# A graph-attention and mixture-of-experts block on one core: reordered ScalarE and VectorE queues, two weight chunks converted in quarters, b2 loaded late

## The chip, the core and the metric

The kernel runs on one core of one Trainium2 chip. The metric is device microseconds (us) of one execution. In what follows PE is TensorE, DVE is VectorE, ACT is ScalarE, POOL is GpSimd and SP is SyncE; the weights come in over SP's DMA queue.

## The reference, cut to what matters

Everything is float32, with 96 tokens of width 1024. `LN` is a layer norm over the width without weights.

```python
h = LN(x)
q = h @ wq.T + bq;  k = h @ wk.T + bk;  v = h @ wv.T + bv
q2 = heads(q @ wiq.T + biq); k2 = heads(k @ wik.T + bik); v2 = heads(v @ wiv.T + biv)   # 16 heads of 64
attn = softmax(q2 @ k2.T / 8 + mask(src, dst, edge_type))          # mask from 1536 edges
x = x + (attn @ v2) @ wo.T + bo
h = LN(x)
logits = h @ Wr + br                     # 8 experts, the two largest are kept, softmax over them
gate = softmax(where(logits >= second_largest, logits, -inf))
x = x + sum_e gate[e] * (gelu(h @ W1[e] + b1[e]) @ W2[e] + b2[e])
```

## The kernel before, in words

There are nine matrices of 4 MB. Each is cut into four chunks of 1 MB, so 36 chunks, numbered 0 to 35 in the order of the list `ORDER`. SP issues one DMA per chunk into a ring of ten slots (`ring`, line 317); chunk c goes into the slot of chunk c - 10 and is issued only when that one has been read.

Chunks come in two kinds. Most are the stationary operand of float32 matmuls, and PE reads them from the ring as they are (line 772; 64 matmul records a chunk). The twelve chunks of V (4, 8, 12, 16), of the inner V (20 to 23) and of W2 (32 to 35) are the moving operand. ACT first writes a rounded copy `w_hi` (`split_hi`, line 394) and DVE the remainder `w_lo = ring - w_hi` (`split_lo`, line 597); PE then runs three matmuls per 128 rows (`split_chunk`, lines 835 to 837, twelve a chunk). There are four buffers of `w_hi` and `w_lo`. Chunks 4 and 8 (`EARLY`) are converted in two halves, `early_split_hi` and `early_split_lo`, so that PE can begin on the first half.

Each engine has one instruction stream, written out by hand, and takes it in order; semaphores join them. The streams' parts that matter here are these.

- PE: chunk 16, the first half of the scores (`all_scores(0)`), chunk 17, the transposes of V's second half (`values_transposed(1)`, line 890), chunks 18 and 19, chunk 20, the second half of the scores, chunk 21, transposes of the probabilities, chunk 22, `attend(0)`, chunk 23, transposes, chunk 24, `attend(1)`, chunks 25 to 27 (the output projection wo), sums for the second layer norm between the four column blocks of chunk 27 (`x1_mean`), chunks 28 to 31 (W1), 32 to 35 (W2).
- ACT around V's second half: `split_hi` of 12, 16, 20, 21, then `value_rows(1)` (line 403, V's rows out of PSUM, which `values_transposed(1)` waits for), `softmax_exp(0)` and `(1)`, `value_hi(1)`, `split_hi` of 22 and 23, and so on.
- DVE there: `split_lo(20)`, `scores(0)`, `scores(1)`, `split_lo(21)`, `normalise(0)`, `normalise(1)`, `value_tiles(1)`, `value_lo(1)` (which chunk 20's matmuls wait for), `split_lo(22)`, ...
- DVE later: `split_lo(32)`, `split_lo(33)`, then four `residual` additions (line 681), which make `x1 = x + attention` out of chunks 26 and 27, and which `x1_mean` on PE waits for; then `x1c = x1 - mean` (line 691), the sum of its squares over tiles (line 694, after ACT's Square of line 476), which one matmul of PE (line 1001) waits for after chunk 28.
- b2 (8 x 1024) is loaded three times into 24 rows by three DMAs on ACT's queue (line 440). ACT rounds it (line 452), DVE makes the remainder in the stack (line 646), and PE uses it at line 1027, just before W2.

Of the kernel before, what the change touches and what calls it, by code (L numbers as in the profile page):

```python
# [5 lines left out]
ALU = mybir.AluOpType  # L6
ACT = mybir.ActivationFunctionType
F32 = mybir.dt.float32
# [13 lines left out]
EXPERTS = 8  # L22
# [9 lines left out]
PER = 2  # L32
HALF = D // 2
KG = KT // 2
# [10 lines left out]
SPLIT = [c for c in range(CHUNKS) if ORDER[c][0] in NATURAL]  # L45
# [3 lines left out]
EARLY = (4, 8)  # L49
STACK = 3 * EXPERTS  # L50
STACK_ROWS = slice(96, 96 + STACK)
# [9 lines left out]
def gnn_ffn_kernel(nc, xT, x, weights, cols, edge_cols, edge_rows, type_weights, bo, b1, br, b2, out):  # L61
    ctx = ExitStack()
    with ctx:
# [237 lines left out]
        def parts_of(c):  # L301
            return SPLIT.index(c) % PARTS

        def landed(engine, c):
            engine.wait_ge(w_landed[c % RING], 16 * (c // RING + 1))

# [74 lines left out]
        @block.scalar  # L381
        def _(act):
            act.dma_start(x_sb[:, SUM_TILES:KT, :], xT[:, SUM_TILES:KT, :]).then_inc(x_rest_landed, 16)

            act.wait_ge(centered, 4)
            act.activation(sq[:, :, :], xc[:, :, :], ACT.Square).then_inc(squared, 1)
            act.copy(x_hi[:, :, :], xc[:, :, :]).then_inc(x_hi_done, 1)

            def split_hi(c):
                landed(act, c)  # L390
                if SPLIT.index(c) >= PARTS:

                    act.wait_ge(chunk_done, SPLIT[SPLIT.index(c) - PARTS] + 1)
                act.copy(w_hi[:, parts_of(c)], ring[:, c % RING]).then_inc(hi_done, 1)  # L394

            def early_split_hi(c):
                landed(act, c)
                act.copy(w_hi[:, parts_of(c), 0:PER], ring[:, c % RING, 0:PER]).then_inc(early_hi, 1)  # L398
                act.copy(w_hi[:, parts_of(c), PER:], ring[:, c % RING, PER:]).then_inc(hi_done, 1)

            def value_rows(h):
                act.wait_ge(chunk_done, last_chunk_of(WV, h) + 1)
                act.activation(cut(nat, h), stat[0:N, :], ACT.Copy, scale=rstd_n[:, 0:1]).then_inc(v_nat, 1)

            def value_hi(i):
                act.wait_ge(v_ready, i + 1)
                act.copy(quad(v_hi, i), quad(v, i)).then_inc(v_hi_done, 1)

            def softmax_exp(g):
                act.wait_ge(prob_ready, g + 1)  # L410
                for i in range(4):
                    last = act.activation(prob[0:N, g, i], prob[0:N, g, i], ACT.Exp, bias=smax[:, g, i:i + 1],  # L412
                                          accum_out=ssum[:, g, i:i + 1])
                last.then_inc(exped, 1)

            def probT_copy(g):
                act.wait_ge(probT_done, g + 1)
                act.copy(probT[0:N, g], aux[g][0:N, 0:4 * N].rearrange("p (h n) -> p h n", h=4)).then_inc(probT_out, 1)

            def v2n_copy(h):  # L420
                act.wait_ge(chunk_done, last_chunk_of(WIV, h) + 1)
                act.copy(v2n[:, 8 * h:8 * h + 8], iv_bank[h][0:N, :].rearrange("p (h d) -> p h d", h=8))\
                    .then_inc(v2n_out, 1)

            def gelu(h):
                act.wait_ge(hid_ready, h + 1)
                for e in range(KG * h, KG * (h + 1)):
                    last = act.activation(hid[:, e], hid[:, e], ACT.Gelu, bias=late_cols[:, 1, e:e + 1])
                last.then_inc(gelu_done, 1)

            def hidden_hi(h):
                act.wait_ge(weighed, h + 1)
                act.copy(quad(h_hi, h), quad(hid, h)).then_inc(hid_hi, 1)

            early_split_hi(4)
            for i in range(3):
                act.wait_ge(keys_done, i + 1)
                act.copy(keys[:, 512 * i:512 * (i + 1)], aux[i][:, :]).then_inc(keys_out, 1)
            for group in range(3):
                act.dma_start(b2_all[STACK_ROWS.start + EXPERTS * group:STACK_ROWS.start + EXPERTS * (group + 1), :], b2)\  # L440
                    .then_inc(b2_landed, 16)
            early_split_hi(8)
            act.wait_ge(rstd_n_ready, 1)
            value_rows(0)
            act.wait_ge(tw_landed, 16)
            act.activation(tw[:, 1, :], tw[:, 0, :], ACT.Abs).then_inc(act_step, 1)
            act.wait_ge(act_step, 1)
            act.activation(tw[:, 2, :], tw[:, 1, :], ACT.Exp, scale=-1.0).then_inc(act_step, 1)
            act.wait_ge(act_step, 2)
            act.activation(tw[:, 3, :], tw[:, 2, :], ACT.Ln, bias=1.0).then_inc(tw_ready, 1)  # L450
            act.wait_ge(b2_landed, 48)
            act.copy(b2_stack, b2_sb).then_inc(b2_hi, 1)
            act.dma_start(br_sb[:, :], br.to_broadcast([N, EXPERTS])).then_inc(small_landed, 16)
            value_hi(0)
            split_hi(12)
            split_hi(16)
            split_hi(20)
            split_hi(21)
            value_rows(1)
            softmax_exp(0)  # L460
            softmax_exp(1)
            value_hi(1)
            split_hi(22)
            split_hi(23)
            softmax_exp(2)
            probT_copy(0)
            probT_copy(1)
            v2n_copy(0)
            softmax_exp(3)
            probT_copy(2)  # L470
            probT_copy(3)
            v2n_copy(1)
            split_hi(32)
            split_hi(33)
            act.wait_ge(x1_centered, 4)
            act.activation(x1_sq[:, :, :], x1c[:, :, :], ACT.Square).then_inc(x1_squared, 1)
            split_hi(34)
            act.wait_ge(logits_ready, 1)
            act.activation(gate[:, :], logit[:, :], ACT.Exp, bias=ntop[:, :]).then_inc(gate_exped, 1)
            act.activation(ntop[:, :], ntop[:, :], ACT.Gelu)  # L480
            act.wait_ge(gateT_done, 1)
            act.copy(gateT, aux[2][STACK_ROWS, 0:N]).then_inc(gateT_out, 1)
            gelu(0)
            hidden_hi(0)
            split_hi(35)
            gelu(1)
            hidden_hi(1)

        @block.vector
        def _(dve):  # L490
# [107 lines left out]
                                  ALU.subtract).then_inc(lo_done, 1)  # L598

            def early_split_lo(c):  # L600
                for made, done, part_ in ((early_hi, early_lo, slice(0, PER)), (hi_done, lo_done, slice(PER, KG))):
                    dve.wait_ge(made, (EARLY if made is early_hi else SPLIT).index(c) + 1)
                    dve.tensor_tensor(w_lo[:, parts_of(c), part_], ring[:, c % RING, part_],  # L603
                                      w_hi[:, parts_of(c), part_].bitcast(F32), ALU.subtract).then_inc(done, 1)

            def value_tiles(i):
                dve.wait_ge(vT_done, i + 1)
# [19 lines left out]
            for i in range(2):  # L627
# [13 lines left out]
            dve.tensor_tensor(x_sb[:, :, :], x_sb[:, :, :], column(late_cols[:, 0, :], KT), ALU.add).then_inc(xb_ready, 1)  # L641
            evacuate(5)
            value_tiles(0)
            dve.wait_ge(low_rows_ready, 1)
            dve.wait_ge(b2_hi, 1)
            dve.scalar_tensor_tensor(b2_stack, b2_stack.bitcast(F32), low_rows[STACK_ROWS, :], b2_sb,
                                     ALU.mult, ALU.add).then_inc(b2_split, 1)
            evacuate(6)
            value_lo(0)
            split_lo(12)  # L650
# [3 lines left out]
            evacuate(9)  # L654
            split_lo(16)
            evacuate(10)
            split_lo(20)
            scores(0)
            scores(1)
            evacuate(11)  # L660
            split_lo(21)
            normalise(0)
            normalise(1)
            evacuate(12)
            value_tiles(1)
            value_lo(1)
            evacuate(13)
            split_lo(22)
            scores(2)
            scores(3)  # L670
# [2 lines left out]
            normalise(3)  # L673
            attention_sum(0)
            attention_sum(1)
            split_lo(32)
            split_lo(33)

            def residual(done, count, first, end, from_):
                dve.wait_ge(done, count)  # L680
# [9 lines left out]
            for i in range(4):  # L690
                dve.tensor_tensor(pair_of(x1c, i), pair_of(x1, i), of_token(stat[:, 0:N], PER), ALU.subtract)\
                    .then_inc(x1_centered, 1)
            dve.wait_ge(x1_squared, 1)
            dve.tensor_reduce(part[:, 0], x1_sq[:, :, :].rearrange("p t n -> p n t"), axis=AX_X, op=ALU.add)\
                .then_inc(x1_sums, 1)
# [72 lines left out]
        def _(pe):  # L768
# [53 lines left out]

            def split_chunk(c, hi, lo, to, first=0, end=HALF):
                m, kg, h = chunk_of(c)
                if c in EARLY:
                    pe.wait_ge(early_lo, EARLY.index(c) + 1)
                else:
                    pe.wait_ge(lo_done, SPLIT.index(c) + 1)
                out_ = to[0:N, first:end]
                for i in range(KG):  # L830
                    kt = KG * kg + i
                    if c in EARLY and i == PER:
                        pe.wait_ge(lo_done, SPLIT.index(c) + 1)
                    w_h, w_l = w_hi[:, parts_of(c), i, first:end], w_lo[:, parts_of(c), i, first:end]
                    nc.tensor.matmul(out_, hi[:, kt], w_h, start=(m != W2 and kt == 0), stop=False)  # L835
                    nc.tensor.matmul(out_, hi[:, kt], w_l, start=False, stop=False)  # L836
# [247 lines left out]
```

## Time and profile before

| | |
|---|---|
| median of three runs | 133.56 us (133.34 to 133.6) |
| the profiled execution's own time | 133.89 us |
| its span, first to last instruction | 132.1 us |
| PE busy | 120.9 us, 92% of the span |
| DVE busy | 73.6 us, 56% |
| ACT busy | 48.2 us, 36% |
| DMA | 39.00 MB, at 402 to 429 GB/s in most slices of the span until 89 us |

The span is what the rows of the trace are measured on; what lies around it, 1.8 us, is taken as unchanged. A start in the trace is counted from the span's start.

### The profile page before, as it was taken

To read this page: it belongs to the slowest core of one execution; us is meant where nothing else is said; L and a number is where in the kernel's file an instruction comes from. 1 tells how busy PE (TensorE), PEld (TensorE's weight loads), DVE (VectorE), ACT (ScalarE), POOL (GpSimd) and SP (SyncE) were. 2 spreads that over 40 slices of the span, in tenths; PEclk is the share of its full clock that TensorE was granted. 3 is DMA by queue.
4 is the path that set the end of the run, shared out by engine and by line. 5 is a ranking of instruction groups with operands and counts; after the bars stand their busy time and mean duration, and the time that the engine had idled before them with its cause. 6 is when DMAs were issued, how large, how long until landed. Compare 5 with 4: busy or idle time off the path is not lost.

```text
span 132.1 us, 4254 instructions
## 1 busy us (share of the span) xinstructions
PE 120.9 (92%) x1920; PEld 102.9 (78%) x1920; DVE 73.6 (56%) x152; ACT 48.2 (36%) x83; POOL 17.2 (13%) x46
## 2 busy tenths in 40 slices
PE   6899987999999999998495999999959999999992
PEld 2489955898799889867394676799958999868881
DVE  0554939946357941803996797201873639667031
ACT  3040055005385005007985748044600713491000
POOL 7205079960000000000000000000000010000000
PEclk9999999999999999999999999999999999999999
DMA  4999999999999999999999999999930000000012
GB/s 129 401 419 423 414 429 415 274 404 420 412 424 410 422 419 417 424 417 419 419 424 414 419 424 419 419 419 315 350 151 5 5 0 5 0 0 5 0 37 82
DMA packets 6421, 39.00 MB, mean 295 GB/s; under 512 B 1210, under 2 KB 1674, under 8 KB 1796
## 3 DMA queue, kind: packets, MB, share of 16 engines
q1 hardware_dynamic: 6100, 38.49, 72.3%
q8 instruction: 15, 0.25, 0.7%
q10 hardware_dynamic: 304, 0.25, 0.7%
q14 instruction: 2, 0.02, 0.0%
HBM read 38.34 MB, written 0.39 MB: 293 GB/s over the span
## 4 chain that ended last, share of the span: by engine, by line
PE 42%; DMA 34%; DVE 13%; ACT 4%; SPq 3%; issue 2%; DVEq 0%
DMA ring<-weights 34%; PE acc L772 19%; DVE w_lo L597 5%; ACT w_hi L394 3%; PE stat L835 3%; PE aux L835 2%; PE aux L837 2%; PE stat L837 2%; PE aux L836 2%; PE stat L836 2%; DVE smax L585 2%; DVE prob L581 2%; PE stat L772 1%; SPq L317 1%; PE aux L984 1%
## 5 line engine op out<-in xcount | busy, mean ns | idle before, releaser
L772 PE MATMUL acc<-k,ring 128*64 128x96 f32 x704 | 30.8, 247 | 0.0
L772 PEld LDWEIGHTS acc<-k,ring 128*64 128x64 f32 x704 | 29.5, 137 | 1.2 <-issue 0.8
L597 DVE TENSOR_TENSOR w_lo<-ring,w_hi 128x2048 fp32r<-128x2048 f32 x10 | 22.9, 2287 | 9.1 <-ACT w_hi L394 9.1
L394 ACT CAST w_hi<-ring 128x2048 fp32r<-128x2048 f32 x10 | 18.9, 1899 | 20.6 <-DMA ring<-weights 20.6
L772 PE MATMUL acc<-q,ring 128*64 128x96 f32 x512 | 22.6, 247 | 0.0
L772 PEld LDWEIGHTS acc<-q,ring 128*64 128x64 f32 x512 | 21.5, 137 | 1.1 <-issue 0.8
L772 PE MATMUL acc<-xc,ring 128*64 128x96 f32 x256 | 11.4, 247 | 0.7 <-DVE xc L505 0.6
L374 POOL TENSOR_SCALAR hot<-scratch,ecol_f,code 128x96 bf16<-128x96 f32 x12 | 11.4, 967 | 3.7 <-DVE code L541 3.7
L772 PEld LDWEIGHTS acc<-xc,ring 128*64 128x64 f32 x256 | 10.7, 137 | 1.4 <-DMA ring<-weights 1.4
L379 POOL TENSOR_TENSOR rstd_n<-rscr_n,mhalf 96x1 f32<-96x1 f32 x1 | 0.6, 569 | 77.9 <-DVE rscr_n L697 77.9
L398 ACT CAST w_hi<-ring 128x1024 fp32r<-128x1024 f32 x2 | 2.1, 1046 | 17.6 <-DMA ring<-weights 17.6
L533 DVE TENSOR_TENSOR k<-acc,cols_sb 128x192 f32<-128x192 f32 (+1 forms) x6 | 2.5, 422 | 10.0 <-PE acc L772 10.0
L835 PE MATMUL stat<-w_hi,h_hi 128*96 128x512 f32 x16 | 6.6, 412 | 1.4 <-DVE w_lo L603 1.4
L412 ACT ACTIVATE prob<-prob,smax 96x96 f32<-96x96 f32 x16 | 5.8, 365 | 2.3 <-DVE smax L586 2.3
L603 DVE TENSOR_TENSOR w_lo<-ring,w_hi 128x1024 fp32r<-128x1024 f32 x4 | 4.9, 1264 | 3.1 <-ACT w_hi L398 3.1
L837 PE MATMUL stat<-w_hi,h_lo 128*96 128x512 f32 x16 | 6.3, 394 | 0.0
L836 PE MATMUL stat<-w_lo,h_hi 128*96 128x512 f32 x16 | 6.3, 392 | 0.0
L835 PE MATMUL aux<-w_hi,h_hi 128*96 128x512 f32 (+1 forms) x16 | 5.5, 343 | 0.0
L837 PE MATMUL aux<-w_hi,h_lo 128*96 128x512 f32 (+1 forms) x16 | 5.4, 337 | 0.0
L836 PE MATMUL aux<-w_lo,h_hi 128*96 128x512 f32 (+1 forms) x16 | 5.4, 336 | 0.0
L835 PEld LDWEIGHTS stat<-w_hi,h_hi 128*96 128x96 f32 x16 | 2.6, 161 | 3.1 <-issue 1.9
L618 DVE TENSOR_TENSOR k<-aux,cols_sb 128x384 f32<-128x384 f32 x2 | 1.1, 558 | 6.9 <-PE aux L943 6.9
(178 smaller groups left out, 172.2 us busy)
## 6 DMA issues: line engine op xcount, KB each, us to landing
ring<-weights SPq DMA_DIRECT2D x36, 1024.0 KB, 17.4
x_sb<-xT SPq DMA_DIRECT2D x1, 240.0 KB, 3.0
out<-v2n_all SPq DMA_DIRECT2D x1, 192.0 KB, 2.1
out<-v2n_all SPq DMA_DIRECT2D x2, 96.0 KB, 1.7
x_sb<-xT ACTq DMA_DIRECT2D x1, 144.0 KB, 3.2
b_all<-b ACTq DMA_DIRECT2D x3, 32.0 KB
cols_sb<-cols SPq DMA_DIRECT2D x1, 56.0 KB, 7.4
ecol<-edge_cols SPq DMA_DIRECT2D x1, 18.0 KB, 8.5
```

The lines of the kernel that those rows point to most:

```text
L374: last = pool.tensor_scalar(dst_hot[:, c], iota_f[:, :], ecol_f[:, 1, c:c + 1], code[:, c:c + 1], ALU.is_equal, ALU.mult)
L394: act.copy(w_hi[:, parts_of(c)], ring[:, c % RING]).then_inc(hi_done, 1)
L412: last = act.activation(prob[0:N, g, i], prob[0:N, g, i], ACT.Exp, bias=smax[:, g, i:i + 1], accum_out=ssum[:, g, i:i + 1])
L533: dve.tensor_tensor(to, from_, b, ALU.add).then_inc(evac, 1)
L581: dve.scalar_tensor_tensor(s, aux[g][0:N, 0:4 * N].rearrange("p (h n) -> p h n", h=4), SCALE, mask[:, :].unsqueeze(1).to_broadcast([N, 4, ...
L585: then(dve.tensor_reduce(smax[:, g], s, axis=AX_X, op=ALU.max))
L597: dve.tensor_tensor(w_lo[:, parts_of(c)], ring[:, c % RING], w_hi[:, parts_of(c)].bitcast(F32), ALU.subtract).then_inc(lo_done, 1)
L603: dve.tensor_tensor(w_lo[:, parts_of(c), part_], ring[:, c % RING, part_], w_hi[:, parts_of(c), part_].bitcast(F32), ALU.subtract).then_in ...
L772: last = nc.tensor.matmul(to[j:j + STRIP, first:first + N], w[:, j:j + STRIP], rhs, start=start, stop=stop)
L835: nc.tensor.matmul(out_, hi[:, kt], w_h, start=(m != W2 and kt == 0), stop=False)
L836: nc.tensor.matmul(out_, hi[:, kt], w_l, start=False, stop=False)
L837: last = nc.tensor.matmul(out_, lo[:, kt], w_h, start=False, stop=(kt == KT - 1))
```

## The change

- Chunks 4 and 8 are converted and consumed in four quarters in place of two halves.
- ACT takes `value_rows(1)` ahead of `split_hi(20)`, then `softmax_exp(0)`, `value_hi(1)`, `softmax_exp(1)`, and only then `split_hi(21)`.
- DVE takes `scores(0)` and `scores(1)` ahead of `split_lo(20)`; `value_tiles(1)` and `value_lo(1)` come around `split_lo(20)`, ahead of both `normalise`, and `split_lo(21)` behind them.
- `split_lo(33)` moves behind the residuals and the four subtractions of line 691.
- The three loads of b2 are issued after `v2n_copy(0)` and no longer ahead of `early_split_hi(8)`; its rounding on ACT moves to just ahead of `split_hi(32)`, its remainder on DVE to just ahead of `split_lo(32)`.

```diff
+        def early_count(c, i):
+            return (KG - 1) * EARLY.index(c) + i + 1
...
             def early_split_hi(c):
                 landed(act, c)
-                act.copy(w_hi[:, parts_of(c), 0:PER], ring[:, c % RING, 0:PER]).then_inc(early_hi, 1)
-                act.copy(w_hi[:, parts_of(c), PER:], ring[:, c % RING, PER:]).then_inc(hi_done, 1)
+                for i in range(KG):
+                    act.copy(w_hi[:, parts_of(c), i], ring[:, c % RING, i])\
+                        .then_inc(hi_done if i == KG - 1 else early_hi, 1)
...
-            for group in range(3):
-                act.dma_start(b2_all[STACK_ROWS.start + EXPERTS * group:STACK_ROWS.start + EXPERTS * (group + 1), :], b2)\
-                    .then_inc(b2_landed, 16)
             early_split_hi(8)
...
-            act.wait_ge(b2_landed, 48)
-            act.copy(b2_stack, b2_sb).then_inc(b2_hi, 1)
...
             split_hi(16)
+            value_rows(1)
             split_hi(20)
+            softmax_exp(0)
+            value_hi(1)
+            softmax_exp(1)
             split_hi(21)
-            value_rows(1)
-            softmax_exp(0)
-            softmax_exp(1)
-            value_hi(1)
             split_hi(22)
...
             v2n_copy(0)
+            for group in range(3):
+                act.dma_start(b2_all[STACK_ROWS.start + EXPERTS * group:STACK_ROWS.start + EXPERTS * (group + 1), :], b2)\
+                    .then_inc(b2_landed, 16)
             softmax_exp(3)
...
             v2n_copy(1)
+            act.wait_ge(b2_landed, 48)
+            act.copy(b2_stack, b2_sb).then_inc(b2_hi, 1)
             split_hi(32)
...
             def early_split_lo(c):
-                for made, done, part_ in ((early_hi, early_lo, slice(0, PER)), (hi_done, lo_done, slice(PER, KG))):
...
+                for i in range(KG):
+                    last = i == KG - 1
+                    dve.wait_ge(*((hi_done, SPLIT.index(c) + 1) if last else (early_hi, early_count(c, i))))
...
             value_tiles(0)
-            dve.wait_ge(low_rows_ready, 1)
-            dve.wait_ge(b2_hi, 1)
-            dve.scalar_tensor_tensor(b2_stack, b2_stack.bitcast(F32), low_rows[STACK_ROWS, :], b2_sb,
-                                     ALU.mult, ALU.add).then_inc(b2_split, 1)
...
-            split_lo(20)
             scores(0)
             scores(1)
             evacuate(11)
+            value_tiles(1)
+            split_lo(20)
+            value_lo(1)
+            evacuate(12)
+            normalise(0)
+            evacuate(13)
+            normalise(1)
             split_lo(21)
-            normalise(0)
-            normalise(1)
-            evacuate(12)
-            value_tiles(1)
-            value_lo(1)
-            evacuate(13)
             split_lo(22)
...
             attention_sum(1)
+            dve.wait_ge(low_rows_ready, 1)
+            dve.wait_ge(b2_hi, 1)
+            dve.scalar_tensor_tensor(b2_stack, b2_stack.bitcast(F32), low_rows[STACK_ROWS, :], b2_sb,
+                                     ALU.mult, ALU.add).then_inc(b2_split, 1)
             split_lo(32)
-            split_lo(33)
...
                 dve.tensor_tensor(pair_of(x1c, i), pair_of(x1, i), of_token(stat[:, 0:N], PER), ALU.subtract)\
                     .then_inc(x1_centered, 1)
+            split_lo(33)
...
             def split_chunk(c, hi, lo, to, first=0, end=HALF):
-                    if c in EARLY and i == PER:
-                        pe.wait_ge(lo_done, SPLIT.index(c) + 1)
+                    if c in EARLY:
+                        pe.wait_ge(*((lo_done, SPLIT.index(c) + 1) if i == KG - 1 else (early_lo, early_count(c, i))))
```

## Rows read from the trace of the kernel before

**Rows 1.** Who PE waited for, whole span: us in total, times, longest

```profile
PE aux L890 <- ACT v2n_all L403: 2.4, 1, 2.4
PE stat L835 <- DVE w_lo L603: 1.4, 1, 1.4
PE stat L835 <- DVE v_lo L613: 1.4, 1, 1.4
PE stat L772 <- DVE q L681: 1.4, 1, 1.4
```

**Rows 2.** The chain that ended last, 80 to 110 us: start, us, what

```profile
80.76 12.61 DMA ring<-weights
...
93.39 1.91 ACT w_hi L394
...
97.54 0.56 DVE q L681
...
98.15 0.88 PE stat L772 x16
```

**Rows 3.** ACT in order of time: start, us, what, idle time before it

```profile
18.09 1.05 ACT L398 CAST w_hi<-ring 128x1024 fp32r<-128x1024 f32 x1 [9.65 <-DMA ring<-weights]
...
19.27 0.85 ACTq L440 DMA_DIRECT2D b_all<-b  x2
...
37.70 1.04 ACT L452 CAST b_stack_all<-b_all 24x1024 fp32r<-24x1024 f32 x1
...
59.57 1.90 ACT L394 CAST w_hi<-ring 128x2048 fp32r<-128x2048 f32 x1 [8.03 <-DMA ring<-weights]
...
63.85 0.68 ACT L403 ACTIVATE v2n_all<-stat,rstd_n 96x512 f32<-96x512 f32 x1
64.54 1.28 ACT L412 ACT_TABLE_LOAD   x1
...
79.97 0.60 ACT L422 COPY v2n_all<-stat 96x512 f32<-96x512 f32 x1
...
90.90 1.90 ACT L394 CAST w_hi<-ring 128x2048 fp32r<-128x2048 f32 x1 [3.12 <-DMA ring<-weights]
```

**Rows 4.** DVE in order of time, the same columns

```profile
19.23 2.53 DVE L603 TENSOR_TENSOR w_lo<-ring,w_hi 128x1024 fp32r<-128x1024 f32 x2 [2.06 <-ACT w_hi L398]
...
38.94 1.28 DVE L646 SCALAR_TENSOR_TENSOR b_stack_all<-b_stack_all,low_rows,b_all 24x1024 fp32r<-24x1024 f32 x1
...
71.41 0.56 DVE L613 TENSOR_TENSOR v_lo<-xc,v_hi 128x384 fp32r<-128x384 f32 x1 [0.58 <-ACT v_hi L407]
...
95.33 2.29 DVE L597 TENSOR_TENSOR w_lo<-ring,w_hi 128x2048 fp32r<-128x2048 f32 x1 [0.20 <-ACT w_hi L394]
...
101.88 1.15 DVE L691 TENSOR_TENSOR k<-q,stat 128x192 f32<-128x192 f32 x4 [0.90 <-PE stat L772]
103.94 1.54 DVE L694 TENSOR_REDUCE part<-k 128x96 f32<-128x768 f32 x1 [0.91 <-ACT k L476]
```

**Rows 5.** DMA queues, 20 to 27 us: packets, MB, share; q10 is ACT's

```profile
q10 hardware_dynamic: 48, 0.10, 5.0%
```

**Rows 6.** Stretches: us, engines' busy, granted clock, DMA share, GB/s

```profile
23.00:26.00 3.00, 3.00 (x63) 2.62 (x63) 2.96 (x21) 0.00 (x0) 3.00 (x5) 1.00 1.04 274
27.00:37.00 10.00, 9.98 (x175) 8.63 (x173) 4.38 (x6) 3.80 (x6) 1.64 (x2) 1.00 1.01 414
```

**Rows 7.** PE in order of time: start, us, what, idle before

```profile
4.11 1.23 PE L772 MATMUL stat<-x_sb,mean_w 128*64 128x96 f32 x12
...
105.97 0.33 PE L1001 MATMUL stat<-mean_w,part 128*96 128x1 f32 x2
```

**Rows 8.** Three stretches without a matmul, columns as in rows 6

```profile
62.30:64.60 2.30, 0.00 (x0) 0.00 (x0) 2.27 (x3) 2.28 (x3) 0.00 (x0) 1.00 1.03 420
...
129.70:131.90 2.20, 0.00 (x0) 0.00 (x0) 0.36 (x1) 0.00 (x0) 0.00 (x0) 1.00 0.25 71
132.00:132.10 0.10, 0.00 (x0) 0.00 (x0) 0.00 (x0) 0.00 (x0) 0.00 (x0) 0.50 0.00 0
```

More of the change, by code:

```diff
@@ L600, in early_split_lo @@
             def early_split_lo(c):
-                for made, done, part_ in ((early_hi, early_lo, slice(0, PER)), (hi_done, lo_done, slice(PER, KG))):
-                    dve.wait_ge(made, (EARLY if made is early_hi else SPLIT).index(c) + 1)
-                    dve.tensor_tensor(w_lo[:, parts_of(c), part_], ring[:, c % RING, part_],
-                                      w_hi[:, parts_of(c), part_].bitcast(F32), ALU.subtract).then_inc(done, 1)
+                for i in range(KG):
+                    last = i == KG - 1
+                    dve.wait_ge(*((hi_done, SPLIT.index(c) + 1) if last else (early_hi, early_count(c, i))))
+                    dve.tensor_tensor(w_lo[:, parts_of(c), i], ring[:, c % RING, i],
+                                      w_hi[:, parts_of(c), i].bitcast(F32), ALU.subtract)\
+                        .then_inc(lo_done if last else early_lo, 1)
             def value_tiles(i):
@@ L824, in split_chunk @@
                 m, kg, h = chunk_of(c)
-                if c in EARLY:
-                    pe.wait_ge(early_lo, EARLY.index(c) + 1)
-                else:
+                if c not in EARLY:
                     pe.wait_ge(lo_done, SPLIT.index(c) + 1)
```

## The prediction, made before the result was known

> **What bounds the kernel now.** First the view of who PE waited for [rows 1]. PE is busy 92% of the span and waits four times: 1.4 us for chunk 4's first `w_lo`, 2.4 us for V's rows before the transposes of V's second half, 1.4 us for `v_lo` before chunk 20, 1.4 us for x1 in the middle of chunk 27. Together 6.6 us: what an order of ACT and DVE can win back at most, if nothing takes their place.
>
> Then the chain of waits [rows 2], read backwards from the last of the four. PE goes on at 98.15 once the residual (97.54) is made. That stood behind `split_lo(33)` on DVE (95.33, 2.29 us [rows 4]), that behind `split_hi(33)` (93.39), and that behind the landing of chunk 33: 80.76 + 12.61 = 93.37. So the wait for x1 is really a wait for a weight chunk of W2, which PE uses only after all of W1; its conversion merely stands in front on DVE. From landing to PE going on: 98.15 - 93.39 = 4.76 us.
>
> Then ACT in order of time [rows 3]. `value_rows(1)` (63.85) needs only chunk 16, but stands behind `split_hi(20)`, which waits 8.03 us for its chunk to land (59.57), and `split_hi(21)`. That makes the 2.4 us wait. DVE [rows 4] hangs on the same landing: `v_lo` comes at 71.41, after two `split_lo`, two scores and two normalisations.
>
> **The change, part by part.** *Quarters.* A half costs ACT 1.05 us and DVE 2.53 / 2 = 1.27 [rows 3, 4]. A whole chunk costs ACT 1.90, so a half more is 0.85, and a quarter 1.05 - 0.42 = 0.63; DVE's quarter lies between 0.63 and, with ACT's kind of fixed cost, 0.75: I take 0.7. PE starts chunk 4 at 18.09 + 0.63 + 0.7 + 0.1 for semaphores = 19.5. It started about 20.6 before (19.23 + 1.3), so 1.1 us are won. The extra fixed costs (two more instructions on each engine, some 0.2 us each) lie where ACT had waited 9.65 us for the DMA, and DVE 2.06. Chunk 8 keeps PE's lead the same way.
>
> *V's rows ahead of `split_hi(20)`.* ACT is free, waiting for the landing at 59.57, so the copy is done before PE arrives and the whole 2.4 us goes.
>
> *Scores, values, softmax.* PE would come to chunk 20 at 72.0 - 1.1 - 2.4 - 1.4 = 67.1. ACT ends `w_hi(20)` at 61.5, then the table load (1.28) and four exponentials, then `value_hi(1)`; there are 5 us for it until `v_lo` (0.56) must start at 66.5. On DVE, V's tiles come from transposes that now end about 61.7 and have `split_lo(20)` (2.29) between them and `v_lo`: about 65.3. Both fit, so I take the 1.4 us as gone. Copies among the exponentials made no table load before (one load stands at 64.54). Queued behind are `split_lo(21)`, `(22)` and `(23)`; with `split_hi(21)` about 68 and 2.2 us each they come within some tenths of PE's arrival. What a shortfall costs here is swallowed by the next part.
>
> So PE reaches the wait for x1 1.1 + 2.4 + 1.4 = 4.9 us earlier: 98.15 - 1.4 = 96.8 before, 91.9 now.
>
> *`split_lo(33)` behind the residuals, and what is late next.* DVE still has `split_lo(32)` in front of the residuals, and chunk 32 landed at 90.90, where ACT had waited 3.12 us for it [rows 3]. An order cannot make it land earlier: chunk 33 had been issued 12.6 us before it landed, so the DMA works off a backlog, and slots that come free sooner only lengthen it. With the same 4.76 us PE goes on at 95.66. The wait therefore stays and grows to 95.66 - 91.9 = 3.8 us, and of the 4.9 us won ahead and the 1.4 us of the old wait only the distance of two landings counts: 98.15 - 95.66 = **2.49 us**.
>
> *The price of the moved `split_lo(33)`.* It now stands between the subtractions (ending 101.88 + 1.15 = 103.03) and the sum of squares. That sum began at 103.94 and ended 1.54 us later at 105.48; PE asked for it at 105.97 [rows 7]. Now it begins 2.2 us after 103.03 and ends 105.23 + 1.54 = 106.77. PE waits **0.8 us**, all on its path. Behind this, every step hangs on PE as before.
>
> *b2.* ACT's 1.04 us and DVE's 1.28 [rows 3, 4] go from places where PE did not wait for them to a stretch where both engines wait for chunk 32 (3.12 us idle on ACT): nothing, as long as b2 has landed. Issued at 19.27, all its packets lie in 20 to 27 [rows 5], so at most 7.7 us. Now the issue stands behind `v2n_copy(0)`, 79.97 before, about 75 now; with 7.7 us it lands about 83 to 85, and must by 89.8, or `split_hi(32)` is late by each further us. The three issues (0.85 us for two) come ahead of `softmax_exp(3)`, which has PE's chunk 23 to hide it.
>
> b2 costs the weights' DMA more than its 0.1 MB: 274 GB/s in 23 to 26 against 414 later [rows 6], (414 - 274) x 3 / 414 = 1.0 us of landings. It is now paid between 77 and 85 and no longer before 26, in both cases ahead of chunk 32's landing. So I leave 90.90; the bounds are 1.0 us earlier and 1.0 us later. The Trainium skill (DMA: Bandwidth & Descriptors, section "Issuing engines are not separate DMA queues") says that transfers issued by different engines run on the same 16 DMA engines and interleave; by that, moving b2 moves the cost without removing it, and the dip in these rows agrees.
>
> *The clock.* A 3.8 us wait is longer than any that PE had. Over 2.3 us without a matmul the granted clock stayed 1.00 (62.3 to 64.6), but at the end, without a matmul from 129.7, it stood at 0.50 in 132.0 to 132.1 [rows 8]: 1.2 GHz in place of 2.4. The start shows what that costs: the same sums of line 772 took 1.23 us for 12 at 4.11 [rows 7] and 0.88 us for 16 at 98.15 [rows 2], about twice the time each. I expect the clock to fall in this wait and to be low for a while after 95.66, where PE alone is the chain until 103 us. How long: at least nothing (no fall, or back up at once), at most as at the start, where the 12 matmuls until 5.34 were still slow: 5.3 us, of which half is lost, 2.7 us. As the fall comes late in a wait and the work behind it is dense, I take a little over the middle, 2.9 us low, **1.45 us** lost. The Trainium skill (TensorE: Matmul & The Clock Gate, "Part 1: The HAM clock gate") says the halved clock is the default and activity lifts it. By that rule a long wait is paid for again after it ends, which these rows show only at the start and the end.
>
> **Sum.** 2.49 - 0.8 - 1.45 = 0.25 us faster. The profiled execution took 133.89 us, so 133.6; the median of the runs shown is 0.33 lower, so 133.3 for it. In this text 0.2%, 0.27 us, is what a measurement can tell from no change.
>
> **The rivals.** *The clock stays up.* For it: three waits up to 2.4 us left it at 1.00. Against: this one is half as long again, and there is the fall at the end. Then 2.49 - 0.8 = 1.7 us faster, 131.9. Chance 0.2.
>
> *b2's dip doesn't come back*, because it belonged to what else was in flight at 23 us, and chunk 32 lands 1.0 us or more earlier. For it: nothing but b2's packets in the dip ties it to b2. Against: they lie just there. Then PE's wait is 2.8 us, the clock may stay, and 1.7 + 1.0 = 2.7 us are won, 130.9; with a fall about 132. Chance 0.13.
>
> *Slower: the low clock lasts.* Place: behind the wait for x1. Price: if it is low for as long as at the start, 2.65 us; 133.56 - 1.7 + 2.65 = 134.5. It decides once the low clock costs more than 1.7 us. For it: the start's row; against: the fall comes late. Chance 0.09. b2 landing after 91.5 would do the same by ACT's queue; the 7.7 us speak against it: 0.03.
>
> **How the numbers follow.** The forecast has 0.55 and its own range is 132.6 to 134.4 (0.7 to 2.5 us lost to the clock). With the other cases 8 in 10 lie in 131.3 to 134.3. Of the forecast's 0.55, about 0.27 are faster by over 0.27 us, 0.18 within, 0.10 slower. Adding 0.33 faster from two rivals and 0.12 slower from the rest: 0.6, 0.18 and 0.22, which I round to 0.6, 0.2, 0.2.
>
> **What would show it.** Right, if PE's list of waits has lost those on line 403 and line 613, and holds one of about 3.8 us for line 681 and a new one of about 0.8 us at line 1001 for the sum of line 694; if chunk 32's `split_hi` starts near 90.9; and if the granted clock is below 1.00 between 94 and 100 us. Wrong, if chunk 32 starts over 1 us from there; if PE meets a new wait between 61 and 91 us that outlasts the one for x1 (`split_lo(21)` is nearest to it); if ACT waits for b2 ahead of `split_hi(32)`; or if the clock row stays at 1.00, which is the second case.

## The result: slower, not faster, and the profile after

| | before | after |
|---|---|---|
| median of four runs each, taken in turn | 133.45 us (133.24 to 133.6) | 135.94 us (134.9 to 135.96) |
| ratio after to before, with its 95% interval | | 1.0169 [1.0118, 1.0219] |
| the profiled execution, its span | 133.89, 132.1 us | 135.94, 134.2 us |
| mean granted clock of PE over that span | 0.999 | 0.975 |

The change costs 1.7% where 0.25 us had been expected as a gain. In the lists below a ratio leaves out runs over 1.5% above the fastest of their kernel and a median does not, which is why the two can differ; where the runs of one kernel scatter, their times are given by the mean granted clock of the run.

The lines of the kernel after have moved: the matmul of line 772 is L779, the residual L687, the sum of squares L701 and its matmul L1006, `split_hi` L398, `split_lo` L602, the quarters L403 and L609, `value_rows` L408, b2's loads, rounding and remainder L470, L477 and L681.

First, who PE waited for in the kernel after, whole span, with columns as in [rows 1]:

```profile
PE stat L779 <- DVE q L687: 4.7, 1, 4.7
...
PE stat L1006 <- DVE part L701: 0.6, 1, 0.6
PE stat L840 <- DVE w_lo L602: 0.4, 1, 0.4
PE stat L840 <- DVE w_lo L609: 0.4, 1, 0.4
```

The waits for V's rows and for `v_lo` of [rows 1] are gone, and that for chunk 4's first part is down from 1.4 to 0.4. The wait for x1 has grown from 1.4 to 4.7 us and a new one of 0.6 us stands at the sum of squares. PE had reached the place of the x1 wait at 98.15 - 1.36 = 96.8 before; now it reaches it at 96.93 - 4.70 = 92.23. The reordering did win 4.6 us up to there.

Then the chain of waits from 70 us on, as in [rows 2]:

```profile
73.07 19.09 DMA ring<-weights
...
92.19 1.91 ACT w_hi L398
...
96.33 0.56 DVE q L687
...
96.93 1.55 PE stat L779 x16
```

The chain has the same links as before, but it now starts at chunk 32 and no longer at chunk 33. Chunk 32 lands at 73.07 + 19.09 = 92.16, and PE goes on 96.93 - 92.16 = 4.77 us later; behind chunk 33, which had landed at 93.37, it had been 98.15 - 93.37 = 4.78. Only the landing differs from what was expected: 92.16 and not 90.90. The last row also has 16 matmuls take 1.55 us where they took 0.88 in [rows 2].

ACT in order of time shows where the weights stood on the way there (start, us, what, idle time before):

```profile
28.08 2.18 ACT L403 CAST w_hi<-ring 128x512 fp32r<-128x512 f32 x4 [6.15 <-DMA ring<-weights]
...
39.59 1.90 ACT L398 CAST w_hi<-ring 128x2048 fp32r<-128x2048 f32 x1 [1.26 <-DMA ring<-weights]
...
59.41 1.90 ACT L398 CAST w_hi<-ring 128x2048 fp32r<-128x2048 f32 x1 [0.68 <-DMA ring<-weights]
...
83.25 1.04 ACT L477 CAST b_stack_all<-b_all 24x1024 fp32r<-24x1024 f32 x1
...
92.19 1.90 ACT L398 CAST w_hi<-ring 128x2048 fp32r<-128x2048 f32 x1 [7.90 <-DMA ring<-weights]
```

These are chunks 8, 12, 20 and 32, with b2's rounding between the last two. Each waited for its landing; chunk 20's wait reads 0.68 us and no longer 8.03, as `value_rows(1)` at 58.05 now lies within it. Chunk 20 comes 0.16 us earlier than before (59.57 in [rows 3]); chunk 32 comes 1.29 us later (90.90 there). What went wrong with the weights lies between those two, and b2's load is what stands there.

The stretches, with columns as in [rows 6], the last three of each row being granted clock, DMA share and GB/s:

```profile
23.00:26.00 3.00, 3.00 (x78) 3.00 (x76) 2.93 (x20) 0.00 (x0) 3.00 (x5) 1.00 1.02 423
26.00:36.00 10.00, 10.00 (x183) 8.75 (x179) 5.17 (x8) 4.11 (x8) 2.32 (x2) 1.00 0.99 396
...
79.00:82.00 3.00, 3.00 (x19) 2.19 (x17) 0.81 (x2) 0.12 (x1) 0.00 (x0) 1.00 0.93 249
...
95.60:102.30 6.70, 5.37 (x62) 5.15 (x63) 2.05 (x5) 0.98 (x1) 0.00 (x0) 0.50 0.11 45
```

The dip to 274 GB/s at 23 to 26 of [rows 6] is gone (423), and one to 249 stands at 79 to 82, with b2. By the rate around it, that is (423 - 249) x 3 / 423 = 1.2 us of landings. And the granted clock is at its lower level, 1.2 GHz, from 95.6 to 102.3, of which PE worked 5.4 us.

Last, PE from the wait for x1 to the first matmuls of W1 (chunk 28), start and us first:

```profile
96.93 1.55 PE L779 MATMUL stat<-q,mean_w 128*64 128x96 f32 x16 [4.70 <-DVE q L687]
...
104.53 2.86 PE L779 MATMUL acc<-k,ring 128*64 128x96 f32 x64
```

From the end of the wait to chunk 28 PE takes 104.53 - 96.93 = 7.60 us. Before it took 103.18 - 98.15 = 5.03 for the same work at the full clock, by this row of the kernel before:

```profile
103.18 2.86 PE L772 MATMUL acc<-k,ring 128*64 128x96 f32 x64
```

The clock therefore cost 2.57 us. The balance of the two profiled executions: 98.15 - 96.93 = 1.22 us won at the wait, 2.57 lost to the clock, 0.64 to the new wait, together 1.99 us slower; the spans differ by 2.1.

### The profile page after: what moved, and what is told of

The parts are those of the page before. It is cut to its first block, busy times and chain, and to the rows that moved or that the text cites. A ratio compares the mean times of both kernels' runs of the same rounds, so it can differ in the third digit from the quotient of the medians.

```text
span 134.2 us, 4262 instructions
## 1 busy us (share of the span) xinstructions
PE 123.7 (92%) x1920; PEld 105.2 (78%) x1920; DVE 73.5 (55%) x156; ACT 48.3 (36%) x87; POOL 17.0 (13%) x46
## 4 chain that ended last, share of the span: by engine, by line
PE 46%; DMA 36%; DVE 10%; ACT 3%; issue 2%; SPq 0%; DVEq 0%
DMA ring<-weights 36%; PE acc L779 24%; DVE w_lo L602 7%; ACT w_hi L398 3%; PE stat L779 2%; PE aux L840 2%; PE aux L842 2%; PE aux L841 2%; PE aux L779 2%; PE stat L840 2%; PE stat L842 1%; PE stat L841 1%; PE aux L1022 1%; DVE part L701 1%; PE aux L1009 1%
## 5 line engine op out<-in xcount | busy, mean ns | idle before, releaser
L779 PE MATMUL acc<-k,ring 128*64 128x96 f32 x704 | 30.8, 247 | 0.0
L779 PEld LDWEIGHTS acc<-k,ring 128*64 128x64 f32 x704 | 29.5, 137 | 1.2 <-issue 0.7
L602 DVE TENSOR_TENSOR w_lo<-ring,w_hi 128x2048 fp32r<-128x2048 f32 x10 | 22.8, 2285 | 7.6 <-ACT w_hi L398 7.6
L398 ACT CAST w_hi<-ring 128x2048 fp32r<-128x2048 f32 x10 | 18.8, 1898 | 18.4 <-DMA ring<-weights 18.4
L779 PE MATMUL acc<-q,ring 128*64 128x96 f32 x512 | 22.4, 247 | 0.0
L779 PEld LDWEIGHTS acc<-q,ring 128*64 128x64 f32 x512 | 21.3, 137 | 1.0 <-issue 0.8
L779 PEld LDWEIGHTS acc<-xc,ring 128*64 128x64 f32 x256 | 10.7, 137 | 1.6 <-DMA ring<-weights 1.6
L779 PE MATMUL acc<-xc,ring 128*64 128x96 f32 x256 | 11.4, 247 | 0.5 <-DMA ring<-weights 0.3
L403 ACT CAST w_hi<-ring 128x512 fp32r<-128x512 f32 x8 | 4.4, 616 | 16.0 <-DMA ring<-weights 16.0
L779 PE MATMUL stat<-q,mean_w 128*64 128x96 f32 x32 | 3.3, 359 | 4.7 <-DVE q L687 4.7
L779 PEld LDWEIGHTS stat<-q,mean_w 128*64 128x64 f32 x32 | 2.6, 215 | 5.0 <-DVE q L687 4.9
L609 DVE TENSOR_TENSOR w_lo<-ring,w_hi 128x512 fp32r<-128x512 f32 x8 | 5.1, 694 | 1.7 <-ACT w_hi L403 1.7
```

The source lines that it names most:

```text
L403: act.copy(w_hi[:, parts_of(c), i], ring[:, c % RING, i])\
L602: dve.tensor_tensor(w_lo[:, parts_of(c)], ring[:, c % RING], w_hi[:, parts_of(c)].bitcast(F32), ALU.subtract).then_inc(lo_done, 1)
L609: dve.tensor_tensor(w_lo[:, parts_of(c), i], ring[:, c % RING, i], w_hi[:, parts_of(c), i].bitcast(F32), ALU.subtract)\
L779: last = nc.tensor.matmul(to[j:j + STRIP, first:first + N], w[:, j:j + STRIP], rhs, start=start, stop=stop)
```

## The experiments

Three questions: did b2's late load hold chunk 32 up; is the low clock a cost of its own; and does the gain of 4.6 us come out if the path no longer waits for W2's weights? The theory is that all three are so. The rivals are that another transfer or the ring's slots delay chunk 32, that the slow matmuls are not the clock's but the memory's or the operands', and that the reordering merely moves the loss.

**b2's loads, rounding and remainder back to their early places**, everything else as after.

```diff
+            for group in range(3):
+                act.dma_start(b2_all[STACK_ROWS.start + EXPERTS * group:STACK_ROWS.start + EXPERTS * (group + 1), :], b2)\
+                    .then_inc(b2_landed, 16)
             early_split_hi(8)
...
             v2n_copy(0)
-            for group in range(3):
...
```

> The changed kernel with b2's three loads, its rounding and its remainder put back to where they stood before; all else stays changed. If b2's late load is what made chunk 32 land at 92.16 in place of 90.88, split_hi(32) starts near 90.9, PE goes on 1.3 us earlier (95.7 in place of 96.9), and the time is 134.7 us with the same price of the low clock, less if the shorter wait lets the clock stay up longer (133.0 with none). If the later landing has another cause (instruction fetches on one DMA engine, or the order of the slots), chunk 32 still lands near 92.2 and the time stays near 135.9.

Ratio 0.9927 [0.9884, 0.997], median of ten runs 133.8 us against 133.69 before. The ten runs scatter with their granted clock: 131.8 to 132.3 us at 1.00 (three runs), 133.7 to 134.2 at 0.987 (four), 134.6 to 135.0 at 0.974 (three). Chunk 32 on ACT, and PE behind the wait for x1:

```profile
91.01 1.90 ACT L398 CAST w_hi<-ring 128x2048 fp32r<-128x2048 f32 x1 [7.66 <-DMA ring<-weights]
```

```profile
95.76 1.07 PE L779 MATMUL stat<-q,mean_w 128*64 128x96 f32 x16 [3.40 <-DVE q L687]
...
102.44 2.86 PE L779 MATMUL acc<-k,ring 128*64 128x96 f32 x64
```

Chunk 32 is back at 91.01, 1.18 us earlier than in the kernel after, with b2's place as the only difference. The ring's slots are not the cause: chunk 32 was issued at 73.2 us here and at 73.1 in the kernel after (75.5 before). PE goes on at 95.76, within 0.1 us of the 95.66 of the prediction, after 3.4 us. From there to chunk 28 are 6.68 us, so the clock cost 1.65 here, and the stretches show it at 0.50 in

```profile
96.40:99.60 3.20, 3.20 (x44) 3.20 (x42) 0.26 (x1) 0.00 (x0) 0.00 (x0) 0.50 0.10 36
```

Without the move of b2 the path goes as forecast up to the end of that wait. The time shows no clear gain even so: the profiled execution took 133.87 us, against 133.89 before, and the other nine lie on both sides of that.

**b2 late alone**, in the kernel before: the same move the other way.

> The kernel before with one part of the change alone: b2's loads, rounding and remainder at the late places. If the late load delays the weights by 1.3 us wherever the other parts stand, split_hi of chunks 32 and 33 start near 92.2 and 94.7, PE goes on after its wait for x1 at 99.4 in place of 98.15, and the time is 1.3 us longer, 134.9; more where the longer wait of 2.6 us lowers the clock (up to 136.5). If the delay belongs to the reordered queues, or the early load cost just as much, the chunks land at 90.9 and 93.4 and the time stays at 133.6.

Ratio 1.0143 [1.0091, 1.0195], median 135.36 us against 133.52. In this order PE waits for chunk 33, as before:

```profile
94.22 1.90 ACT L394 CAST w_hi<-ring 128x2048 fp32r<-128x2048 f32 x1 [0.57 <-DMA ring<-weights]
```

```profile
98.97 1.26 PE L772 MATMUL stat<-q,mean_w 128*64 128x96 f32 x16 [2.65 <-DVE q L681]
```

It starts at 94.22 where it was 93.39 in [rows 2], and PE goes on 4.75 us behind it: 0.82 us later than before. The wait of 2.65 us was followed by the low clock as well; the first 16 matmuls took 1.26 us, and the mean clock of this execution was 0.975 (it was 0.53 from 20.6 to 24 us, too). Two of the four runs had the full mean clock and still took 135.3 and 135.4, more than 0.82 us above before. Only the profiled execution has a trace, so what those two lost is open. The move is a loss by itself in any case.

**No load of b2 at all**, as after otherwise: the rows are filled with zeros, so b2 is missing from the output.

```diff
-            for group in range(3):
-                act.dma_start(b2_all[STACK_ROWS.start + EXPERTS * group:STACK_ROWS.start + EXPERTS * (group + 1), :], b2)\
-                    .then_inc(b2_landed, 16)
...
+            dve.memset(b2_sb, 0.0).then_inc(b2_landed, 1)
```

> The changed kernel without the three loads of b2; a memset on DVE fills the rows instead, so b2 is left out of the output. It asks what an early b2 cost chunk 32. If the early load cost nothing by then, because another delay of the weights stood over it, chunk 32 lands near 90.9 as in the kernel before, and the time is that of the first experiment (131.8 to 135.0 by its clock). If the early load's dip of some 1 us counted in full, as the prediction had it, chunk 32 lands 1.0 us or more ahead of the kernel before, near 89.8, and PE goes on near 94.6. In both, chunks 8 and 12 are converted at the changed kernel's times, 28.1 and 39.6.

Ratio 0.9958 [0.9912, 1.0004], median 133.52 us against 133.58 before, with 132.0 at the full clock, 133.2 to 133.6 at 0.987 and 134.7 at 0.974. Chunk 32 on ACT, and the two stretches in which b2 made a dip:

```profile
90.74 1.90 ACT L398 CAST w_hi<-ring 128x2048 fp32r<-128x2048 f32 x1 [6.56 <-DMA ring<-weights]
```

```profile
23.00:26.00 3.00, 3.00 (x78) 3.00 (x76) 2.93 (x20) 0.00 (x0) 3.00 (x5) 1.00 1.00 418
79.00:82.00 3.00, 3.00 (x21) 2.13 (x19) 0.69 (x2) 0.23 (x1) 0.00 (x0) 1.00 1.02 423
```

Neither dip is there, so both belong to b2. Against the late load chunk 32 gains 92.19 - 90.74 = 1.45 us. But against the early load in the same order it gains only 91.01 - 90.74 = 0.27 us (0.16 against the kernel before, [rows 3]). The early dip hardly cost chunk 32's landing anything: chunk 8 came at 28.06 without it (29.66 before), and by chunk 12 the lead was gone, 39.46 against 39.66.

The stream of weights as a whole kept its lead, though. Up to 79 us the weights' queue had moved 31.57 MB without b2 and 31.11 with b2 early; the 0.46 MB are 1.1 us at 420 GB/s. What hardly came earlier are the last parts of the chunks. The trace marks each landing in 16 steps, and the landing is the last of them. Of chunk 32, in us:

| all else as after | no b2 | b2 early | b2 late |
|---|---|---|---|
| ninth step | 87.54 | 88.95 | 89.00 |
| last step | 90.71 | 90.99 | 92.16 |

So the early load cost the ninth step 1.4 us and the last 0.3, the late one both 1.45. The lead of the last parts went between chunks 9 and 10, where the small load of `type_weights` stands in SP's queue: the last steps of these two lie 34.41 - 30.54 = 3.9 us apart without b2, and 34.72 - 32.19 = 2.5 with b2 early. Why they were held up there, and only without an early b2, isn't shown.

**PE kept busy in the wait for x1**: sixteen matmuls on data that lies there, into a buffer that is overwritten later (the trace holds records of fifteen).

```diff
+                    if t == 1:
+                        for i in range(16):
+                            nc.tensor.matmul(acc[2][:, :], hot[:, 0:P], hot[:, 0:512], start=True, stop=True)
                     pe.wait_ge(x1_ready, t)
```

> The changed kernel, with 16 bf16 matmuls of 128x512 without use put on PE in front of its wait for x1 (3.5 us of the 4.7 us wait; their result is overwritten). If the halved clock after the wait is what costs, the granted clock stays 1.00, PE goes on at 96.9 as in the changed kernel, and the time falls by 2.65 us to 133.3. If the clock is a bystander and the stretch behind the wait is slow for another reason (contention of the moved DVE and ACT work), the time stays at 135.9 or rises.

Ratio 0.997 [0.9949, 0.9991], median 133.4 us: seven of nine runs at the full clock, 132.65 to 133.82, two at 0.987, 135.0 and 135.5. PE in order of time:

```profile
92.24 3.40 PE L981 MATMUL acc<-hot 128*128 128x512 bf16 x15 [0.16 <-issue]
...
96.94 0.88 PE L779 MATMUL stat<-q,mean_w 128*64 128x96 f32 x16 [1.31 <-DVE q L687]
...
101.97 2.86 PE L779 MATMUL acc<-k,ring 128*64 128x96 f32 x64
```

PE goes on at 96.94, as in the kernel after (96.93), so b2's delay is still paid. But the 16 sums are back at 0.88 us, and it is 101.97 - 96.94 = 5.03 us to chunk 28, to the hundredth what the kernel before took. The median is 135.94 - 133.4 = 2.5 us below that of the kernel after. The matmuls do no work on the output: only the clock differs, and the rival in which the operands or the memory slow these sums falls. The Trainium skill (TensorE: Matmul & The Clock Gate, "Part 1: The HAM clock gate") has the clock set by how busy PE was of late; this pair of kernels agrees, with 0.50 behind the empty wait and 1.00 behind the filled one.

**W2's remainders out of the path**: as after, but `split_lo(32)` and `(33)` behind the layer norm, where DVE has time before W2.

```diff
-            split_lo(32)
...
-            split_lo(33)
             dve.wait_ge(x1_squared, 1)
...
             gate_split()
+            split_lo(32)
             gate_diagonals(0)
...
             hidden(0)
-            split_lo(34)
+            split_lo(33)
             weigh(0)
...
             hidden(1)
-            split_lo(35)
+            split_lo(34)
             weigh(1)
             hidden_lo(1)
+            split_lo(35)
```

> The changed kernel with DVE's remainders of chunks 32 and 33 both moved out of the way of x1: 32 behind gate_split, 33 behind hidden(0), 34 behind hidden(1), 35 last. If the wait for chunk 32 is where all the gain of the earlier reordering went, PE finds x1 without a wait, the clock stays up, the wait at line 1006 goes too, and 4.7 + 2.65 + 0.64 = 8.0 us are won against the changed kernel: 127.9 us. If the reordering ahead had gained nothing real, or another engine limits there, the wait only gets a new name and the time stays over 131. DVE has to place 4.5 us in W1 in two idle stretches; if they don't fit, PE waits at W2's first chunk and up to 2 us come back (130).

Ratio 0.9554 [0.9528, 0.9579], median 127.75 us (127.57 to 127.97), all four at the full clock. This is the best version of the study, 5.9 us below the kernel before (133.69) and 8.2 below the kernel after. All that PE still waited for:

```profile
PE acc L847 <- DVE b_all L504: 1.2, 1, 1.2
PE acc L779 <- DMA ring<-weights: 0.9, 2, 0.6
PE stat L779 <- DMA x_sb<-xT: 0.5, 1, 0.5
```

The waits for x1 and for the sum of squares are gone, and in the stretch in which the kernel after stood still PE is never idle and the clock stays up:

```profile
84.00:96.00 12.00, 12.00 (x269) 11.61 (x266) 3.49 (x7) 3.56 (x3) 0.00 (x0) 1.00 0.98 406
```

**The same with b2 early.**

> The third experiment's kernel (remainders of 32 to 35 all out of the way of x1) with b2 back at its early places. With no one on PE's path waiting for chunk 32, its landing 1.2 us earlier or later should not matter: 127.7 us as with b2 late. If b2's early work on ACT and DVE, or its early dip of the weights' DMA, delays chunks 8 to 20, up to 0.5 us is lost (128.2).

Ratio 0.9582 [0.9544, 0.9619], median 127.99 us. With nothing on the path behind chunk 32, b2's place makes no difference that this shows (127.57 to 127.97 against 127.59 to 128.06).

**W2's remainders behind alone**, in the kernel before.

> The kernel before with the remainders of 32 to 35 out of the way of x1, and nothing of the change. The 1.4 us wait for x1 goes and nothing comes in its place at line 1001: 132.3 us. If the 4.6 us between that and the third experiment's 127.75 are the worth of the quarters and the reordering around V's second half, this fits; if the time is near 128 here too, the reordering is worth nothing.

Ratio 0.991 [0.988, 0.9941], median 132.3 us against 133.52: 1.2 us, near the old x1 wait of 1.4, as expected. From here to 127.75 are 4.55 us, and that is what the quarters and the order around V are worth once the path leads through PE. It agrees with the 4.6 us by which PE came early to the wait in the kernel after.

**V and softmax in the old order**, W2's remainders behind, quarters kept.

```diff
-            value_rows(1)
             split_hi(20)
+            split_hi(21)
+            value_rows(1)
             softmax_exp(0)
...
+            split_lo(20)
             scores(0)
...
```

> The third experiment's kernel with ACT's and DVE's order around V's second half and the softmax put back (quarters and late b2 stay). If that reordering is worth the two waits of 2.4 and 1.4 us that it removes, 3.5 to 3.8 us are lost against 127.75: 131.4. If it wins less because the waits come back elsewhere, the time lies nearer 127.75.

Ratio 0.9907 [0.9873, 0.9941], median of ten runs 132.34 us: 131.48 to 132.0 at the full clock, up to 133.6 at 0.974. The two waits are back,

```profile
PE aux L895 <- ACT v2n_all L408: 2.9, 1, 2.9
PE stat L840 <- DVE v_lo L620: 1.4, 1, 1.4
```

4.3 us together, and the runs at the full clock lie 3.7 to 4.2 us above 127.75. The other runs had a lower mean clock; where it fell in them isn't shown, as the one profiled ran at 1.00.

**Chunks 4 and 8 in halves**, W2's remainders behind, the new order kept.

> The third experiment's kernel with chunks 4 and 8 in halves again. With nothing behind that swallows PE's lead, the quarters' worth shows in full: PE's wait before chunk 4 grows from some 0.3 to 1.4 us, so 1.0 us is lost against 127.75: 128.8. If the lead is swallowed later in the kernel, or the quarters' added instructions cost as much as they win, the time stays at 127.7.

Ratio 0.9642 [0.9586, 0.9697], median 129.2 us: 128.2 and 128.65 at a clock of 0.998 and 1.00, 129.75 and 129.85 at 0.987 and 0.985. The wait of 1.4 us for chunk 4 is back. In the profiled execution, one of the slower two, the granted clock was 0.67 from 20.6 to 24 us, right behind that wait. The quarters are worth 0.5 to 0.9 us where the clock stays up, and 2 us where it falls there; 1.0 was expected.

**`split_lo(33)` moved alone**, in the kernel before.

```diff
             split_lo(32)
-            split_lo(33)
...
+            split_lo(33)
             dve.wait_ge(x1_squared, 1)
```

> The kernel before with one part of the change alone: split_lo(33) behind the four subtractions. PE comes to x1 at 96.8 and the residual behind split_lo(32) is ready at 95.7, so the wait of 1.4 us is gone, and a new one of 0.6 to 0.8 us at line 1001 comes: 0.6 to 0.8 us faster, 132.8 us. If chunk 32's remainder is still too late, the wait stays and the time is 133.5 to 134.2.

Ratio 1.0032 [0.9997, 1.0067], median of ten runs 134.57 us against 133.69. Two runs at the full clock took 133.01, two at 0.987 134.4 and 134.6, six at 0.974 and 0.975 134.3 to 136.1. The expectation of 132.8 is met, within 0.2 us, at the full clock alone. The x1 wait is gone and the small one is there, in the list of waits,

```profile
PE stat L1001 <- DVE part L694: 0.6, 1, 0.6
```

and on the profiled execution, where that wait ended at 105.02, the clock fell 1.9 us behind it:

```profile
106.90:110.20 3.30, 3.30 (x46) 3.30 (x44) 2.57 (x13) 1.78 (x3) 0.00 (x0) 0.50 0.00 0
```

Neither theory had put a fall there. What a step of this kind gains on paper, 0.65 us here, it can lose to the clock.

**`split_lo(33)` back ahead of the residuals**, as after otherwise.

> The changed kernel with split_lo(33) put back ahead of the residuals. If PE's wait for x1 ends 4.76 us after the landing of the last chunk that stands in front on DVE, PE goes on at 94.66 + 4.76 = 99.4 in place of 96.9, the wait at line 1006 goes (0.64), and the time rises by 1.9 us or, with a clock low for longer, more: 137.8 or above. If the order on DVE is not what holds PE, the time stays at 135.9 or falls.

Ratio 1.0293 [1.0211, 1.0376], 136.77 and 138.26 us, the slowest kernel of the study. PE waits for chunk 33 again, which ACT starts on at 94.46:

```profile
99.20 1.55 PE L779 MATMUL stat<-q,mean_w 128*64 128x96 f32 x16 [7.28 <-DVE q L688]
```

PE goes on 99.20 - 94.46 = 4.74 us behind it. Moving `split_lo(33)` was the part of the change that shortened the path, as forecast; PE just waited 7.3 us in place of 4.7 without it. The expected time, 137.8 us or above, counted on a longer low clock behind the longer wait. In the profiled execution, the one of 136.77 us, that did not come (the other ran at a mean clock of 0.962): from 99.20 to chunk 28 are 6.88 us,

```profile
106.08 2.86 PE L779 MATMUL acc<-k,ring 128*64 128x96 f32 x64
```

so the clock cost 1.85 us here (5.03 is the time at the full clock), less than the 2.57 behind 4.7 us.

## Why the prediction was wrong, point by point

**Right: the waits ahead.** Quarters, V's rows and `v_lo` were to bring PE 4.9 us earlier to the wait for x1, to 91.9. It came 4.6 us earlier, at 92.23, and the waits on lines 403 and 613 are gone. The kernel with W2's remainders behind turns all of this into time.

**Right: the gain is swallowed.** Only the distance of two landings was to count, and PE was to go on 4.76 us behind chunk 32. From the start of that conversion it did so by 4.74 us (after) and 4.75 (b2 early), and by 4.74 or 4.75 behind chunk 33 in the two kernels that wait for it.

**Right: the small wait.** 0.8 us were expected at the sum of squares, and 0.64 came.

**Wrong: chunk 32's landing, and with it the sign of the result.** The step that failed is the sentence that b2's dip is "now paid between 77 and 85 and no longer before 26, in both cases ahead of chunk 32's landing. So I leave 90.90". A transfer that moves was taken to move its cost and nothing else. The late one cost 1.45 us against no b2 at all, and taking the early one away gave only 0.27 of the 1.0 us that it had been reckoned at. Without the dip at 23 to 26 the last parts of the chunks were held up between 30 and 35 us instead, so it had cost chunk 32 next to nothing; the dip at 79 to 82 went into the landing whole. The gain of 2.49 us was therefore 1.22. The text had a bound, 1.0 us later, and let the middle stand because both places lie ahead of the same chunk; the 1.29 us that came lie beyond that bound, too. The Trainium skill (DMA: Bandwidth & Descriptors, "Issuing engines are not separate DMA queues") has transfers of all engines interleave on the same 16 DMA engines, and the two dips, 274 and 249 GB/s, agree with it; that the cost is the same at either place didn't follow from it, and the landings show that it is not.

**Off in size: the clock.** 1.45 us were expected for it, from 2.9 us of low clock behind the wait, and 2.57 were lost: PE went on at 96.93 and the clock was low until 102.3, 5.4 us. Where the wait was 3.4 us (b2 early) it cost 1.65, close to the estimate; where it was 2.65 (b2 late alone) 105.65 - 98.97 - 5.03 = 1.65 as well, by this row:

```profile
105.65 2.53 PE L772 MATMUL acc<-k,ring 128*64 128x96 f32 x56
```

The longer wait alone doesn't explain the other 0.9 us, since 7.28 us (`split_lo(33)` back) cost 1.85. There the clock was 0.62 on the mean from 100 to 104 us, so by an estimate it was back up near 103.0, 3.8 us behind 99.20. The price follows how much of the low stretch lies behind the wait, 5.4 or 3.8 us; what decides that isn't shown, and the same kernel's runs differ by more (b2 early: 131.8 to 135.0 us).

By terms of the profile, the miss is 1.27 (landing) + 1.12 (clock) - 0.16 (small wait) = 2.2 us of the 2.3 between the expected span, 0.25 us shorter, and the measured one, 2.1 longer. With b2 left early, the same sum with the measured landing and clock would be 98.15 - 95.76 - 0.65 - 1.65 = 0.1 us faster, and its profiled execution took 133.87 us, against 133.89 before.

**The rivals.** The clock stayed up in none of the four runs of the kernel after (0.975 and 0.987). With PE kept busy in the wait it did, and that was worth 2.5 us; with b2 early three of ten runs had it at 1.00 and took 131.8 to 132.3 us, near the 131.9 of this rival. That b2's dip doesn't come back was wrong: it came, lower than before. The slower rival, 134.5 us by a long low clock, was right in kind, since 2.57 us lie near its 2.65; it fell short of 135.9 by the late chunk. No rival had the dip come back and the early one turn out almost free, which is what happened.

## What to carry to other kernels

A transfer that moves doesn't carry its cost along: b2 cost the awaited landing 0.27 us at the old place and 1.45 at the new one, so look for the next landing that somebody waits for, at both places, and at its last part, not at the rate alone. Gains ahead of a wait for a landing are worth nothing until the wait is taken off the path; here a conversion that PE needs over 20 us later stood in front of a residual, and moving it behind turned a loss of 1.7% into a gain of 4.5%. And a wait of PE has two prices, its length and the matmuls at half the clock behind it, so a change that gathers several short waits into a long one can lose though the sum of them shrinks.

## What the runs showed of the hardware that was not expected

The time of one and the same kernel went with the mean granted clock of the run, in steps: with b2 early 131.8 to 132.3 us at 1.00, 133.7 to 134.2 at 0.987, 134.6 to 135.0 at 0.974. Kernels in which PE hardly waits didn't scatter so (127.57 to 127.97). The kernel before took 133.3 to 134.1 us at 0.987 and 133.6 to 133.8 at 1.00, in 21 of 24 runs, so there the drop cost nothing. Its profiled execution has no such drop, but that of `split_lo(33)` alone has one behind the wait for chunk 4,

```profile
21.60:24.90 3.30, 3.30 (x10) 2.11 (x9) 3.27 (x18) 0.65 (x2) 3.30 (x4) 0.50 1.01 365
```

and there the later wait for V's rows is down from 2.4 to 0.3 us: that wait takes in what was lost ahead of it.

The clock fell behind a wait of only 0.64 us when `split_lo(33)` was moved alone, while the stretch of 2.3 us without a matmul in [rows 8] left it at 1.00. And the wait of 7.28 us cost less behind it than the one of 4.7. The length of a wait alone doesn't decide.

Three loads of 32 KB, of 8 rows each, took the weights' rate from 423 and 418 GB/s to 249 and 274 for some 3 us. Their 0.1 MB would take 0.1 MB / 420 GB/s = 0.24 us at the full rate; the stretch of 79 to 82 lost 1.2 us, and the landing that was waited for moved by 1.45. The 249 GB/s hold b2's own bytes as well: of the weights 0.68 MB moved in that stretch, against 1.27 without b2, and the difference at 420 GB/s is 1.4 us. Why such small loads cost so much isn't shown.
